# Splitting one wait of TensorE at the start of a propagation step

### What is the reference?

```python
K, ALPHA = 10, 0.1
deg_inv_sqrt = jnp.where(deg > 0, jax.lax.rsqrt(deg), 0.0)
norm = deg_inv_sqrt[src] * deg_inv_sqrt[dst]
h = x
def step(xk, _):
    msg = norm[:, None] * xk[src]
    agg = jax.ops.segment_sum(msg, dst, num_segments=n_nodes)
    return ((1.0 - ALPHA) * agg + ALPHA * h, None)
xK, _ = jax.lax.scan(step, x, None, length=K)
...
x = _layernorm(x + relu(xK), axis=-1)
x = _layernorm(x + attention(x, edge_attr, W_att_w, W_att_b, src, dst), axis=-1)
```

### Which lines change?

`updated` starts at 2 instead of 1. The visits with `b != 0` wait for the same number of finished windows as before. A visit with `b == 0` waits at its head for one window fewer, and waits for the last one ahead of its 49th matmul, the one that reads the pieces of window 48. In front of that matmul stand a wait and one semaphore increment more than before.

```diff
         @block.tensor
         def _(eng):
-            eng.sem_inc(updated, 1)
+            eng.sem_inc(updated, 2)
...
                 def body(step, par, j, b, visit):
-                    eng.wait_ge(updated, step * W + 1)
+                    eng.wait_ge(updated, step * W + (1 if b == 0 else 2))
                     eng.wait_ge(loaded[b], 16 * (visit + 1))
                     eng.wait_ge(added[b], visit + 1)
                     out = psum[b][:, 0:2 * P]
 
                     eng.sem_inc(begun_m, 1)
                     for w in range(W):
+                        if b == 0 and w == W - 1:
+                            eng.wait_ge(updated, step * W + 2)
+                            eng.sem_inc(begun_m, 1)
                         m = eng.matmul(out, matrix[b][:, w, :], pieces[par][:, w, :], start=w == 0, stop=w == W - 1)
                     m.then_inc(summed[b], 1)
```

### What does the profiler show before the change?

The page is one execution under the profiler, slowest core; times in us unless marked ns, Lnnn a source line. Parts: engine busy times, 40 slices in busy tenths (PEclk is TensorE's granted clock), DMA queues, the critical chain, the costliest instruction groups (busy, mean ns, idle before and its releaser), DMA issues. The chain is left out here.

```text
span 4055.2 us, 88998 instructions
## 1 busy us (share of the span) xinstructions
PE 3495.3 (86%) x32107; PEld 3171.8 (78%) x32107; DVE 2351.1 (58%) x5307; ACT 1164.8 (29%) x3255; POOL 1177.2 (29%) x940
## 2 busy tenths in 40 slices
PE   2189997999999999999999999999992487878882
PEld 2178886888888888888788888888882487878882
DVE  8588885885334334333343443223227698989997
ACT  7388881000000000000000000000000566666661
POOL 0300000005666666666666666100300000000000
PEclk9999998999999999999999999999996788898886
DMA  3056666457778878778788888544441566666661
GB/s 109 9 213 247 247 247 261 150 163 221 236 247 275 246 241 263 233 257 255 221 258 245 257 267 258 175 154 161 151 142 32 219 250 234 236 233 240 248 237 38
DMA packets 233764, 849.36 MB, mean 209 GB/s; under 512 B 81855, under 2 KB 104435, under 8 KB 208440
## 3 DMA queue, kind: packets, MB, share of 16 engines
q1 hardware_dynamic: 156228, 727.97, 51.8%
q0 software_dynamic: 69984, 58.40, 5.4%
q10 hardware_dynamic: 7307, 59.78, 4.9%
HBM read 609.63 MB, written 236.42 MB: 209 GB/s over the span
## 5 line engine op out<-in xcount | busy, mean ns | idle before, releaser
L1101 PE MATMUL z_ps<-v_pieces,space 128*128 128x256 f16 x21609 | 2379.6, 274 | 58.0 <-DMA space<-adjacency 35.5
L1101 PEld LDWEIGHTS z_ps<-v_pieces,space 128*128 128x128 fp8e4 x21609 | 2122.8, 98 | 314.9 <-issue 61.1
L1017 POOL DMA_INDIRECT edge_list_src<-stage,place x850 | 1079.8, 1270 | 824.1 <-issue 824.1
L1157 DVE SCALAR_TENSOR_TENSOR v_z<-z_ps,k_keep,z_part 128x128 f32 (+1 forms) x441 | 154.7, 351 | 1197.4 <-ACT z_part L1122 1194.8
L1122 ACT ACTIVATE z_part<-z_ps,k_keep 128x128 f32<-128x128 f32 x441 | 158.9, 367 | 2284.8 <-PE z_ps L1101 1792.2
L732 ACT ACTIVATE a_matrix<-a_ps 128x784 fp8e4<-128x784 f32 x392 | 323.0, 825 | 66.1 <-PE a_ps L692 40.4
L703 PE MATMUL a_psz<-v_pieces,a_matrix 128*128 128x256 f16 x2401 | 324.1, 272 | 9.2 <-issue 7.5
L1886 PE MATMUL w_ps_sum<-w_rows_s,w_weights 128*128 128x129 f32 x1862 | 275.2, 303 | 23.1 <-ACT w_weights L1825 23.0
L1817 ACT ACTIVATE w_scores<-w_hot,w_lifted 128x128 f32<-128x128 bf16 x931 | 284.9, 522 | 11.6 <-DVE w_hot L1714 6.0
L1886 PE MATMUL w_ps_sum<-w_rows_d,w_weights 128*128 128x129 f32 x1862 | 283.2, 318 | 0.0
L1886 PEld LDWEIGHTS w_ps_sum<-w_rows_s,w_weights 128*128 128x128 f32 x1862 | 260.1, 209 | 27.2 <-ACT w_weights L1825 26.8
(11 more groups left out here) (291 smaller groups left out, 2220.1 us busy)
## 6 DMA issues: line engine op xcount, KB each, us to landing
space<-adjacency SPq DMA_DIRECT2D x441, 784.0 KB, 9.0
edge_list_src<-zeros SPq DMA_DIRECT2D x49, 1263.5 KB, 6.0
w_rows_s<-edge_list_src SPq DMA_DIRECT2D x49, 1263.5 KB, 7.4
w_rows_d<-edge_list_dst SPq DMA_DIRECT2D x49, 1263.5 KB, 9.5
edge_list_dst<-stage ACTq DMA_DIRECT2D x36, 1163.8 KB
stage<-in_edge_attr_dram SPq DMA_DIRECT2D x36, 1120.0 KB
adjacency<-a_matrix SPq DMA_DIRECT2D x49, 784.0 KB
w_turned_s<-places_src SPq DMA_DIRECT2D x49, 640.0 KB, 6.5
```

The costliest lines, as they stand in the source:

```text
L1017: eng.indirect_dma_start(k["list"][1], bass.IndirectOffsetOnAxis(ap=place[b][:, e:e + 1], axis=0), stage[b][:, e, :], None).then_inc(scatt ...
L1101: m = eng.matmul(out, matrix[b][:, w, :], pieces[par][:, w, :], start=w == 0, stop=w == W - 1)
L1157: eng.scalar_tensor_tensor(now, psum[b][:, 0:P], k["keep"][:, bass.ds(j, 1)], part[b][:, :], ALU.mult, ALU.add).then_inc(added[b], 1)
```

### How long did it take before?

| | before |
|---|---|
| device time, median of 3 runs | 4057.52 us |
| device time of the profiled execution | 4057.05 us |
| its span | 4055.2 us |
| TensorE matmul busy | 3495.3 us, 86% |
| TensorE weight load busy | 3171.8 us, 78% |
| VectorE busy | 2351.1 us, 58% |
| ScalarE busy | 1164.8 us, 29% |
| GpSimd busy | 1177.2 us, 29% |
| matmuls of the nine steps (L1101) | 21609, from 656.3 to 3066.6 us, busy 2379.6 us |

### What was expected?

The prediction took TensorE to set the pace in the nine propagation steps, stopping only between them. Its terms, 13.0 - 1.5 + 2 - 3.8 = 9.7 us less (0.24%), gave 4048 us, between 4040 and 4057 us.

### What happened to the run time?

Run time stayed within half a per cent, down by 0.24%.

The kernel with the change takes 4048.24 us (median of 11 runs, 4041.12 to 4054.36), the kernel before 4057.52 us (11 runs, 4051.43 to 4062.45). The ratio is 0.9976, with a 95% interval of 0.9968 to 0.9984: 9.3 us faster, 6.5 to 13 us by the interval. The profiled execution took 4052.00 us, with a span of 4050.2 us.

A forecast was written before the change was run, and what follows sets the result against it.

The forecast's parts named there:

- The starts that waited for VectorE: Step starts where TensorE waits for VectorE's last pieces: six waits, 13.0 us, should nearly vanish, 1.5 us left.
- TensorE alone sets the pace of all nine steps: Propagation steps: TensorE's matmuls run without a gap through a step, 2401 in 263.94 us, stopping only between steps.
- The two stops where the loop over pairs of steps begins again: Stops of 4.81 and 4.76 us, probably held by the branch back: 2 us of gain from both together.
- The price of 63 late waits: Wait and increment amid a visit's matmuls: at most 0.12 us each, bound 7.6 us, half taken, 3.8 us.
- The strongest case for slower: Each new wait breaks weight-load overlap, about 0.3 us, 19 us against 13 won: 4063 us; slower by over 0.2%: chance 0.06.

### Why was the prediction right in the total, and wrong in its terms?

The prediction was 4048 us, between 4040 and 4057 us, and the kernel takes 4048.24 us. The total is right because wrong terms of opposite sign nearly cancelled, which is luck: the prediction counted on 13.5 us less idle time of TensorE, and in the profiled executions it fell from 30.9 to 30.2 us, while TensorE's busy time, which was expected to grow by the late waits, fell from 2379.6 to 2374.2 us.

The kernel has nine propagation steps, 0 to 8, each of 49 visits (one for each window of 128 nodes) with 49 matmuls. The main cause of the 9.3 us is that TensorE no longer stops at the two starts of steps 7 and 8, where nothing else limits it. These two steps took 524.2 us instead of 531.8 us in the profiled executions, and with the late wait in steps 7 and 8 alone the kernel was 7.7 us faster (ratio 0.9981, 0.9972 to 0.9990). In steps 1 to 6 the edge lists are written beside the products, and the late wait in these six alone made the kernel 5.1 us faster (2 to 9 us).

**The starts that waited for VectorE: 13.0 us over six, with 1.5 us left.** That the 48 matmuls ahead cover VectorE's chain was right: no such stop remains, and none of the 1.5 us is to be seen. Too small was what a stop costs. The prediction took the idle time, about 2.2 us. A step with a stop at its start lasts 265.9 us and one without 262.1 us, 3.8 us less: 1.95 us of idle time, and nearly all of the rest because the granted clock falls from 2.4 to 1.2 GHz behind the stop. With the late wait in steps 1 to 6 alone, steps 7 and 8 had equal stops, 1.95 and 1.98 us, and the clock fell after the second alone; that step's matmuls took 263.94 us against 262.27 us. In the prediction's sum these two starts stand for 3.9 us of idle time, and they brought 7.6.

**TensorE alone sets the pace of all nine steps and stops only between them, so every start is won in full.** This is the step that failed. The trace before already spoke against it: three of its stops, 3.02, 1.09 and 4.24 us, stood inside step 4 and ended with matrix loads. In steps 1 to 6 the edge lists are written by GpSimd's scatters, in batches that take 38.5 us each (41 batches in 1580 us), seven batches to a step. That is 269.8 us a step, where TensorE without a stop needs 262.1 us, and the change doesn't shorten it. SyncE waits for the scatters ahead of its matrix loads, 887.9 us in all before and 912.6 us after. When TensorE runs ahead it empties its seven matrix buffers, and the stalls on matrix loads grew from 8.3 to 20.2 us; in the 4 us around the end of one of 3.95 us the granted clock was down to 0.57 as well. With the scatters left out, the change was worth 21.6 us (4039.38 to 4017.76 us), 14.3 us of them in steps 1 to 6. With them in place the late wait in steps 1 to 6 alone brought 5.1 us (2 to 9 us), so 5 to 12 us of those 14.3 us are given back. How much exactly stays open: the sum of these steps lay between 1610.5 and 1620.0 us in single traces of four kernels that scatter and load the edge rows by SyncE. What in a batch of scatters takes the 38.5 us wasn't tried either.

**The two stops where the loop over pairs of steps begins again: 2 us gained from both.** Nothing was gained. They were 4.81 and 4.76 us, put down to issue, and are 4.79 and 5.22 us after. As the prediction had it, no engine's result was waited for there. But something besides TensorE has a part in them: with the scatters left out and the late wait in place they were 3.12 and 3.23 us. What holds them wasn't tried.

**The price of 63 late waits, seven visits in each of nine steps: 3.8 us.** They cost nothing that can be seen: in steps 7 and 8 the 49th matmul of a visit starts 109 ns after the 48th (109 or 110 ns in single visits), with the late wait between them and without it. The estimate put the 0.12 us by which a window exceeds 49 x 0.1067 us down to the visit's head. It lies in the matmuls: in the last two steps of the kernel after they start 109.2 ns apart on average, inside a visit and across its head alike, against 106.7 ns for 256 columns at 2.4 GHz. Page "TensorE: Matmul & The Clock Gate" of the Trainium skill, section "Wait — 56ns, not 53.3ns?", gives about 2.5 ns per matmul beside the columns at full clock; that makes an estimate of 109.2 ns here, and the trace agrees. The strongest case for slower, 0.3 us lost at each late wait, falls with it.

In sum: the clock's part of about 1.7 us a stop was left out, the late waits and what remains of the stops were counted at 5.3 us and cost nothing, and against that stood what the scatters took back and the 2 us at the loop's return that didn't come.

That SyncE's order, and not the load on the DMA engines, turns the scatters' pace into stalls has two witnesses. Ahead of one stall of 3.95 us SyncE stood for 27.4 us at a wait for the scatters, and in the last 12 us before it issued the loads the DMA engines moved 3 to 50 GB/s; they filled up only when the edge rows and seven late loads came together. And with the edge rows' loads issued by ScalarE, TensorE ran through the first 349 us of the scatters without a stop, with the DMA engines at a busy share of 0.87, where the kernel after had two stalls at 0.78. That kernel was still slower, 4128.66 us, as ScalarE and VectorE then did the waiting. Page "DMA: Bandwidth & Descriptors" of the Trainium skill, section "Anatomy of one DMA — SWDGE (gpsimd) path", says that a DMA's semaphore wait happens on the sequencer that issues it; the trace agrees, since the matrix loads behind the wait were issued late while the DMA engines were nearly idle.

### What carries over to other kernels?

A wait that is moved to the one instruction that needs it is worth the idle time and the slow matmuls behind it, but only where no second chain takes as long. Before such a gain is summed over all steps, look at the other engines' own chains and at waits that stand in the same queue ahead of the bottleneck's loads. A queue that stands hundreds of us at waits for another chain (887.9 us here) is harmless only while the engine it feeds isn't short of data, and three small stalls inside a step were the sign that it was. And judge a right total by its terms: here two of eight starts made most of it.

### What did the runs show of the hardware that wasn't expected?

- In the kernel before, each of TensorE's eight stops between steps, from 1.95 us up, was followed by some us at 1.2 GHz, which costs about 1.7 us on top. Equal stops are not always: one of 1.95 us with the late wait in steps 1 to 6 alone, two of 2.06 and 2.04 us with it in steps 7 and 8 alone, and two of 2.03 us in the kernel before without scatters were followed by the full 2.4 GHz.
- A wait on a semaphore that is already reached, with an increment behind it, in the middle of a row of matmuls cost nothing that can be seen: the next matmul started 109 ns after the one ahead either way.
- Loads that TensorE lacks can be issued late with the DMA engines nearly idle, at 3 to 50 GB/s, when the queue that issues them stands at another load's wait.
- TensorE's stop at the return of the pair loop, where no engine's result is waited for, took 4.8 to 5.2 us with the scatters and 3.1 and 3.2 us without them (both with the change). The cause stays open.
